# Delta rule of a two-layer decoder: decays from running sums spread by transfers, and blocks of 14 inverted as two of 7

## The edit

- The gates of eight sequences of all heads are turned into log decays, and TensorE forms their running sums once per batch of eight sequences, in both layouts. The sums by rows go to DRAM (`decays`), and for each unit a transfer spreads four of them over 112 partitions.
- Log beta minus the running sum of the column's token (`start_dve_bias`) is added to the spread sums by GpSimd, with a minimum with 0, one small operation per sequence. ScalarE takes the exponential of this, which contains beta, and GpSimd multiplies it by one mask (`minus_upto`, -1 up to and with the diagonal). `N0` and `QG` both use this product; its sign is taken back in `norm_w`.
- The product by `upto` of every unit, its bank and the waits on it are gone; TensorE's `keys(a, 4)` moves to its place.
- A block of 14 is inverted as two of 7 at once, in the free dimensions, and the two are joined by two further products and reductions. The calls of `rows` are spread anew.
- SyncE issues `joined` of a head just before its `spread`, and several weights share one semaphore.

```diff
-    k.beta_decay = k.small[:, 0:8, :].rearrange("p a b -> p (a b)").rearrange("p (n h g j) -> p n h g j", n=2, g=NG, j=G)
-    k.gate_rows = k.small[:, 0:8, :].rearrange("p a b -> p (a b)").rearrange("p (n h s) -> p n h s", n=2, h=HEADS)
+    k.gate_rows = k.small[:, 0:8, :].rearrange("p a b -> p (a b)").rearrange("p (n b h s) -> p n b h s", n=2, b=2, h=HEADS)
+    k.cum_rows = [k.silu[0:BATCH * HEADS, :, :].rearrange("p a b -> p (a b)")[:, 2 * GT - (2 - b) * T:2 * GT - (1 - b) * T] for b in range(2)]
     k.gate_cols = [k.big_b[0:16, n, :] for n in (3, 5)]
     k.gamma = k.big_a[0:T, 1, :]
-    k.fade_i = p3(k.big_a[0:T, 5, :])
-    k.gam_s, k.gam_i = p3(k.big_a[0:T, 2, :]), p3(k.big_a[0:T, 3, :])
+    k.gam = [p3(k.big_a[0:T, n, :]) for n in (2, 3)]
...
-    k.NI, k.TI = (k.big_a[:, 0, n * BLOCK * BLOCK:(n + 1) * BLOCK * BLOCK] for n in range(2))
+    wide = BLOCK * (BLOCK + 1)
+    k.NI, k.TI = (k.big_a[:, 0, n * wide:(n + 1) * wide] for n in range(2))
...
+    k.cum = [p3(k.big_a[0:T, 5, :]), p3(cum[0:T, :])]
...
+    k.cum_d = nc.dram_tensor("decays", (2, HEADS, BATCH, T), F32).ap()
...
-    dve.wait_ge(s["soft_plus"], nth(b, 4, 3))
-    dve.scalar_tensor_tensor(t2[:, b], y[:, b], 0.0, t1[:, b], ALU.max, ALU.add)
-    dve.tensor_scalar(bb[:, b], bb[:, b], 1.0, None, ALU.add).then_inc(s["gates"], 1)
-    dve.wait_ge(s["gates"], nth(b, 4, 0))
-    dve.reciprocal(t1[:, b], bb[:, b]).then_inc(s["gates"], 1)
-    dve.wait_ge(s["gates"], nth(b, 4, 1))
-    dve.tensor_copy(k.gate_rows[:, 0, :, at], t1[:, b].rearrange("p s h -> p h s")).then_inc(s["gates"], 1)
+    dve.wait_ge(s["soft_plus"], nth(b, 5, 4))
+    dve.scalar_tensor_tensor(t2[:, b], y[:, b], 0.0, t1[:, b], ALU.max, ALU.add).then_inc(s["gates"], 1)
+    dve.wait_ge(s["gates"], nth(b, 3, 0))
     dve.wait_ge(s["setup_act"], 1)
-    dve.scalar_tensor_tensor(k.gate_rows[:, 1, :, at], t2[:, b].rearrange("p s h -> p h s"), -1.0,
+    dve.scalar_tensor_tensor(k.gate_rows[:, 1, b], t2[:, b].rearrange("p s h -> p h s"), -1.0,
                              k.decay[:, :].unsqueeze(2).to_broadcast([T, HEADS, BATCH]), ALU.mult, ALU.mult).then_inc(s["gates"], 1)
+
+
+def start_dve_bias(dve, k, s, b):
+
+    (y, t1, t2, bb), _, _, _, _ = start_tiles(k)
+    dve.wait_ge(s["cum_ps"], 2 * b + 1)
+    dve.scalar_tensor_tensor(k.gate_rows[:, 0, b], bb[:, b].rearrange("p s h -> p h s"), -1.0,
+                             k.ps[0:T, 6, 0:BATCH * HEADS].rearrange("p (h s) -> p h s", h=HEADS), ALU.mult, ALU.subtract).then_inc(s["gates"], 1)
+
+
+def start_pe_cum(pe, k, s, b):
+
+    pe.wait_ge(s["gates"], nth(b, 3, 1))
+    if b:
+        pe.wait_ge(s["cum_sb"], b)
+    else:
+        pe.wait_ge(s["ba_in"], 1)
+    g = k.gate_rows[:, 1, b].rearrange("p h s -> p (h s)")
+    pe.matmul(k.ps[0:T, 6, 0:BATCH * HEADS], k.upto[:, :], g, start=True, stop=True).then_inc(s["cum_ps"], 1)
+    pe.matmul(k.ps[0:BATCH * HEADS, 5, 0:T], g, k.upto[:, :], start=True, stop=True).then_inc(s["cum_ps"], 1)
+
+
+def start_act_cum(act, k, s, b):
+
+    act.wait_ge(s["cum_ps"], 2 * b + 2)
+    act.activation(k.cum_rows[b], k.ps[0:BATCH * HEADS, 5, 0:T], ACT.Copy).then_inc(s["cum_sb"], 1)
+    act.wait_ge(s["cum_sb"], b + 1)
+    act.dma_start(k.cum_d[b].rearrange("h s t -> (h s) t"), k.cum_rows[b]).then_inc(s["cum_w"], 16)
...
+    act.activation(bb[:, b], bb[:, b], ACT.Ln, bias=1.0).then_inc(s["soft_plus"], 1)
...
-def invert_row(dve, k, s, h, t):
-
-    first = (2 * (BLOCK - 1) + 1) * h + 2 * (t - 1)
+def halves_of(block):
+
+    return block.rearrange("p (e r) -> p e r", e=2)[:, :, 0:HALF * BLOCK].rearrange("p e (c m) -> p e c m", m=BLOCK)[:, :, :, 0:HALF]
+
+
+def invert_half_row(dve, k, s, h, t):
+
+    first = SMALL_DONE * h + (2 * t - 3 if t > 1 else 0)
+    N, inverse = halves_of(k.NI), halves_of(k.TI)
     if t == 1:
         dve.wait_ge(s["ni_in"], 32 * (h + 1))
         if h:
             dve.wait_ge(s["td_w"], 32 * h)
-    if first:
+            dve.wait_ge(s["tri"], first)
+        dve.tensor_copy(inverse[:, :, 0, 1], N[:, :, 0, 1]).then_inc(s["tri"], 1)
+    else:
         dve.wait_ge(s["tri"], first)
-    NI = k.NI.rearrange("p (m t) -> p t m", m=BLOCK)[:, t, 0:t]
-    TI = k.TI.rearrange("p (c m) -> p c m", c=BLOCK)
-    tmp = k.tri_tmp[:, 0:t * t].rearrange("p (c m) -> p c m", c=t)
-    dve.tensor_tensor(tmp, NI.unsqueeze(1).to_broadcast([128, t, t]), TI[:, 0:t, 0:t], ALU.mult).then_inc(s["tri"], 1)
+        tmp = k.tri_tmp[:, 0:2 * t * t].rearrange("p (e c m) -> p e c m", e=2, c=t)
+        dve.tensor_tensor(tmp, N[:, :, 0:t, t].unsqueeze(2).to_broadcast([128, 2, t, t]), inverse[:, :, 0:t, 0:t],
+                          ALU.mult).then_inc(s["tri"], 1)
+        dve.wait_ge(s["tri"], first + 1)
+        dve.tensor_reduce(inverse[:, :, 0:t, t], tmp, AXX, ALU.add).then_inc(s["tri"], 1)
+
+
+def join_halves(dve, k, s, h, part):
+
+    first = SMALL_DONE * h + 2 * HALF - 3 + 2 * part
+    N = k.NI[:, 0:BLOCK * BLOCK].rearrange("p (m t) -> p t m", m=BLOCK)
+    inverse = k.TI[:, 0:BLOCK * BLOCK].rearrange("p (c m) -> p c m", c=BLOCK)
+    shape = [128, HALF, HALF, HALF]
+    tmp = k.tri_tmp[:, 0:HALF ** 3].rearrange("p (c a b) -> p c a b", c=HALF, a=HALF)
+    between = k.tri_tmp[:, HALF ** 3:HALF ** 3 + HALF * HALF].rearrange("p (c a) -> p c a", c=HALF)
+    if part == 0:
+        rows, cols, to = inverse[:, 0:HALF, 0:HALF], N[:, HALF:, 0:HALF], between
+    else:
+        rows, cols, to = between, inverse[:, HALF:, HALF:].rearrange("p n t -> p t n"), inverse[:, 0:HALF, HALF:]
+    dve.wait_ge(s["tri"], first)
+    dve.tensor_tensor(tmp, rows.unsqueeze(2).to_broadcast(shape), cols.unsqueeze(1).to_broadcast(shape), ALU.mult).then_inc(s["tri"], 1)
     dve.wait_ge(s["tri"], first + 1)
-    dve.tensor_reduce(TI[:, 0:t, t], tmp, AXX, ALU.add).then_inc(s["tri"], 1)
+    dve.tensor_reduce(to, tmp, AXX, ALU.add).then_inc(s["tri"], 1)
...
-        elif slot == 3:
-            pe.wait_ge(s["cum"], a + 1)
-            if a:
-                pe.wait_ge(s["gamma"], a)
-            else:
-                pe.wait_ge(s["ba_in"], 1)
-            if a > AHEAD:
-                pe.wait_ge(s["On"], a - AHEAD)
-            for j, c in enumerate(PER_SEQ):
-                ins = pe.matmul(ps[0:T, 6, c], k.soft[0:T, j, :], k.upto[:, :], start=True, stop=True)
-            ins.then_inc(s["logG"], 1)
...
-        pe.wait_ge(s["gamma"], min(u + AHEAD + 1, UNITS))
...
     keys(0, 4)
+    pe.wait_ge(s["c_gdn"], 96)
+    start_pe_cum(pe, k, s, 0)
     start_pe_gates(pe, k, s, 2)
-    pe.wait_ge(s["c_gdn"], 112)
-    keys(0, 3)
     keys(1, 2)
     start_pe_gates(pe, k, s, 3)
     start_pe_tokens(pe, k, s, 2)
     start_pe_tokens(pe, k, s, 3)
-    keys(1, 3)
     keys(0, 10)
     keys(1, 4)
     keys(2, 0)
     keys(1, 10)
     keys(2, 2)
-    keys(2, 3)
+    start_pe_cum(pe, k, s, 1)
     for a in range(3, AHEAD + 1):
-        for slot in (4, 0, 3, 10, 2):
+        for slot in (4, 0, 10, 2):
...
         solve(u, "Y2")
-        keys(a, 3)
+        keys(a, 4)
         if u:
             tail(u - 1, 4)
         solve(u, "Y3")
-        keys(a, 4)
...
-            act.wait_ge(s["logG"], a + 1)
+            act.wait_ge(s["logs"], a + 1)
             if a:
-                act.wait_ge(s["gam"], 4 * a)
-            act.activation(k.gamma, ps[0:T, 6, 0:GT], ACT.Exp).then_inc(s["gamma"], 1)
+                act.wait_ge(s["gam"], a)
+            act.activation(k.gamma, k.soft[0:T, :, :].rearrange("p g t -> p (g t)"), ACT.Exp).then_inc(s["gamma"], 1)
...
-            dve.wait_ge(s["gam"], nth(a, 4, 2))
+            dve.wait_ge(s["gam"], a + 1)
...
-            dve.tensor_tensor(p3(k.N0[a % RINGS]), p3(ps[0:T, k_bank, 0:GT]), k.gam_s, ALU.mult).then_inc(s["N0"], 1)
+            dve.tensor_tensor(p3(k.N0[a % RINGS]), p3(ps[0:T, k_bank, 0:GT]), k.gam[a % 2], ALU.mult).then_inc(s["N0"], 1)
...
-            dve.tensor_tensor(p3(k.QG[a % RINGS]), p3(ps[0:T, q_bank, 0:GT]), k.gam_i, ALU.mult).then_inc(s["QG"], 1)
+            dve.tensor_tensor(p3(k.QG[a % RINGS]), p3(ps[0:T, q_bank, 0:GT]), k.gam[a % 2], ALU.mult).then_inc(s["QG"], 1)
...
-            invert_row(dve, k, s, h, t)
+            if t < HALF:
+                invert_half_row(dve, k, s, h, t)
+            else:
+                join_halves(dve, k, s, h, t - HALF)
...
+            if a == 1 and slot == 2:
+                start_dve_bias(dve, k, s, 0)
+            elif a == 1 and slot == 4:
+                keys(1, 3)
+            elif a == 3 and slot == 2:
+                start_dve_bias(dve, k, s, 1)
             if a == 1 and slot == 10:
                 start_dve_gate_in(dve, k, s, 1)
             elif a == 2 and slot == 2:
                 start_dve_gate_out(dve, k, s, 1)
             elif a == NG + 1 and slot == 3:
-                rows(0, range(1, BLOCK))
+                rows(0, range(1, HALF + 2))
                 rows_first(dve, k, s, 0)
             elif a == NG + 3 and slot == 4:
                 for part in (1, 2, 3):
                 values(0, 7)
```

(177 more changed lines are left out.)

4 lines of the change are left out of this document (1 added, 3 removed).

## The computation

```python
beta = jax.nn.sigmoid(bb)
g = -jnp.exp(A_log) * jax.nn.softplus(aa + dt_bias)
alpha = jnp.exp(g)

def step(S, inp):
    q_t, k_t, v_t, beta_t, alpha_t = inp
    S = S * alpha_t[..., None, None]
    kv = jnp.einsum('bhk,bhkv->bhv', k_t, S)
    S = S + jnp.einsum('bhk,bhv->bhkv', k_t, (v_t - kv) * beta_t[..., None])
    o_t = jnp.einsum('bhk,bhkv->bhv', q_t, S)
    return (S, o_t)
_, o = lax.scan(step, S0, (qt, kt, vt, bt, at))
```

## Where the time went without the edit

| | us |
|---|---|
| median of 3 runs (lowest to highest) | 1900.37 (1899.91 to 1904.96) |
| the profiled execution | 1900.15 |
| its span in the profile | 1898.8 |
| busy: TensorE, VectorE, ScalarE, GpSimd | 1828.3, 1196.1, 712.7, 705.9 |

### One profiled run, no edit

How to read it: one execution, slowest core, us unless ns; L and a number is a source line. 1 busy time by engine, 2 the same in 40 slices (tenths; PEclk the granted TensorE clock), 3 DMA queues, 4 the chain that set the end, 5 groups by cost and what they waited for, 6 DMA issues and landing times.

```text
span 1898.8 us, 40078 instructions
## 1 busy us (share of the span) xinstructions
PE 1828.3 (96%) x15048; PEld 1324.9 (70%) x15048; DVE 1196.1 (63%) x3307; ACT 712.7 (38%) x1883; POOL 705.9 (37%) x758
## 2 busy tenths in 40 slices
PE   7799999999889999999999999999999999999999
PEld 4467777777666666666445766666659979889698
DVE  6878788778646767767766666667665334234332
ACT  4233434343435555554001465655632212122221
POOL 4644544454215766665000267666634000000000
PEclk9899999999999999999999999999999999999999
DMA  6111111111103100100000001001040000000000
GB/s 188 29 23 21 32 17 29 21 25 16 23 13 125 37 26 26 37 26 20 1 1 1 10 20 29 20 20 30 11 178 1 1 11 1 10 1 1 10 1 10
DMA packets 94591, 52.22 MB, mean 28 GB/s; under 512 B 77256, under 2 KB 86336, under 8 KB 93632
## 3 DMA queue, kind: packets, MB, share of 16 engines
q1 hardware_dynamic: 94400, 49.65, 9.8%
HBM read 44.18 MB, written 5.45 MB: 26 GB/s over the span
## 4 chain that ended last, share of the span: by engine, by line
PE 75%; DVE 11%; issue 6%; POOL 4%; ACT 2%; SPq 1%; DMA 1%; DVEq 0%; ACTq 0%; POOLq 0%
PE ps L2536 18%; PE ps L1519 6%; PE ps L2408 5%; PE ps L1541 5%; PE ps L2067 5%; PE ps L1596 4%; PE ps L1557 4%; PE ps L1575 4%; PE ps L556 3%; PE ps L2614 3%; DVE big_b L914 3%; PE ps L686 2%; DVE big_a L507 2%; PE ps L1528 2%; PE ps L1662 2%
## 5 line engine op out<-in xcount | busy, mean ns | idle before, releaser
L1980 POOL TENSOR_TENSOR h_w<-h_w 125x336 int32<-125x336 int32 x384 | 336.3, 906 | 210.6 <-ACT h_w L1761 210.4
L1865 DVE CUSTOM_DVE_ANT_0 h_w<-ps,h_w 112x375 f32<-112x375 f32 x512 | 263.1, 543 | 0.5 <-PE ps L1519 0.2
L914 DVE SCALAR_TENSOR_TENSOR big_b<-ps,taps,big_b 128x444 f32<-128x444 f32 (+2 forms) x288 | 193.9, 673 | 67.7 <-ACT big_b L790 49.6
L1761 ACT ACTIVATE h_w<-ps 125x336 f32<-125x336 f32 x512 | 198.0, 468 | 21.6 <-PE ps L1541 21.6
L272 POOL TENSOR_TENSOR rstd<-var_eps,minus_half 112x4 f32<-112x4 f32 x12 | 12.2, 1018 | 406.5 <-DVE var_eps L259 406.5
L1541 PEld LDWEIGHTS ps<-h_w 32*125 32x125 f32 x3072 | 96.0, 183 | 62.0 <-issue 61.2
L1541 PE MATMUL ps<-h_w 32*125 32x112 f32 x3072 | 118.0, 282 | 7.7 <-DVE h_w L1865 5.0
L1874 DVE TENSOR_TENSOR h_w<-h_w,ps 128x112 f32<-128x112 f32 x128 | 34.7, 271 | 141.7 <-PE ps L1528 141.5
L1519 PE MATMUL ps<-h_w 32*112 32x375 f32 x1024 | 121.2, 519 | 0.8 <-DVE h_w L1865 0.8
L2067 PE MATMUL ps<-expert_w,big_a 128*112 128x512 f32 x256 | 113.6, 595 | 0.0
L556 PE MATMUL ps<-h_w,w 128*128 128x448 f32 x256 | 108.2, 545 | 4.7 <-ACT h_w L812 4.7
(11 more groups left out here) (357 smaller groups left out, 3848.4 us busy)
## 6 DMA issues: line engine op xcount, KB each, us to landing
h_w<-in_h SPq DMA_DIRECT2D x2, 4096.0 KB, 16.9
kq_w<-in_ctxT SPq DMA_DIRECT2D x16, 375.0 KB, 3.1
h_w<-in_ctxT SPq DMA_DIRECT2D x16, 375.0 KB, 3.2
h_w<-in_mask SPq DMA_DIRECT2D x16, 164.1 KB, 3.1
kq_w<-in_kq_w SPq DMA_DIRECT2D x8, 256.0 KB, 3.4
w<-in_vz_w SPq DMA_DIRECT2D x8, 256.0 KB, 3.5
blocks<-h_w SPq DMA_DIRECT2D x128, 12.2 KB
expert_w<-in_expert_w SPq DMA_DIRECT2D x1, 2048.0 KB
```

Source lines behind the costliest of these rows:

```text
L914: dve.scalar_tensor_tensor(p3(dst)[:, :, i:], p3(ps[:, bank, 0:GT])[:, :, 0:T - i], k.taps[:, h, n, TAPS - 1 - i:TAPS - i], p3(dst)[:, :, ...
L1761: act.activation(k.PTx[(4 * Q + r) % RING], ps[0:CK, turned_bank(Q, r), 0:NC * T], ACT.Exp).then_inc(s["exp"], 1)
L1865: dve.tensor_tensor_reduce(k.masked[r % 2], ps[0:T, score_bank(Q, r), 0:S2], k.mask_add[n % 2], -1.0, 3.0e38, ALU.add, ALU.min, k.neg_max[ ...
L1980: pool.tensor_tensor(P.bitcast(I32), P.bitcast(I32), k.mask_I[n % 2], ALU.mult).then_inc(s["weights"], 1)
```

## Measured

Run time went down by 0.70%.

The changed kernel took 1887.74 us (four runs, 1885.8 to 1888.68) against 1900.14 us before (1897.98 to 1904.96): 12.4 us less, a ratio of 0.9930 with a 95% interval from 0.9909 to 0.9951. The forecast was 1876 us, twice this gain, and the measured time lies just above the upper end of its range, 1867 to 1887 us.

What follows compares the result with a forecast made beforehand. TensorE was taken to bound the steady delta rule, and VectorE, GpSimd and latency its start. 1900.4 minus 21.6 (removed product), 1 (smaller waits) and 2 (start) gave about 1876 us, range 1867 to 1887.

Steps and rivals of the forecast that it cites:

- the product that leaves TensorE: Delta rule, steady part: removing the product of upto and soft saves 0.9 us in each of 24 units, minus 21.6 us.
- smaller waits in the steady part: Steady delta rule: less work on VectorE (about 3.4 us a head) and GpSimd buys only smaller waits, minus 1 us.
- the start: Start of the delta rule, bound by VectorE, GpSimd and latency: gains about 2 us, head 7's shorter inversion included.
- Neither bounds the steady part: Steady delta rule: VectorE and GpSimd do not set the pace, TensorE does, busy 61.84 of 63.4 us.
- 1.23 us ahead of the output product: Steady delta rule, TensorE: this wait stays, as the similarity product replaces the removed product as cover.
- the 3.4 forecast: VectorE loses about 3.4 us a head: 13 pairs of small operations become a copy, five pairs and two wider pairs.
- the second batch: Start: the second batch of decays passes through a store and a load before the third unit; unit 2 held up about 3 us.
- The first unit's `N0`: Start: N0 of unit 0, at 33.48 us before, comes some 4 us later; taps of unit 1 fill the gap.
- the forecast's own rival: SyncE's queue: spread rows behind the exchange delay GpSimd, 4 us in 7 heads, start 6 later, 1910 us; given little, slower 3%.
- the queue has more than one unit of lead: SyncE's queue: the reason given for holding the rival of late spread rows, 1910 us, unlikely.

## Afterwards

### Why half of the forecast gain came

The forecast was 24.6 us: 21.6 for the product that leaves TensorE, 1 for smaller waits in the steady part, 2 for the start. Measured were 12.4 us, and the time of 1887.74 us is just above the forecast range of 1867 to 1887. The main cause is the start: the first matrix product of `solve` came 18.3 us later (93.64 to 111.94 us), while the part from there to the cross attention became 31.4 us shorter. The start was thus missed by 20.3 us, and the rest of the delta rule, where 22.6 us were forecast, made up for 8.8 of them, with two errors of opposite sign in its own sum: the product was worth less than forecast and VectorE's shorter work more. That the result came as near as it did to the range is in part luck.

- **That TensorE sets the pace of the steady units was right, the worth of its product was not.** The forecast took the 0.88 us between the starts of neighbouring groups, 0.9 us for each of 24 units, 21.6 us. With a product of the same size put back into the changed kernel, where it occupies 0.88 us in each unit, a head of four units takes 61.13 instead of 58.55 us, 0.65 us a unit, and the kernel 14.8 us more. The rest is a handover to the next product that is 0.1 us slower without it, and a wait for VectorE of 0.48 us a head that it covers. Six such heads make 15.5 us, where the forecast had 21.6.
- **That VectorE's shorter inversion buys 1 us was wrong.** With the old inversion alone put back the kernel took 1898.77 us, 11.0 more, and a head 59.92 instead of 58.55 us. The failed step was "Neither bounds the steady part": it is an average. VectorE was busy for 82% of a head in the kernel before, but not evenly. With the old inversion it does eleven of the thirteen rows within one unit, the operation that TensorE needs comes late there, and TensorE waits 1.29 us. The forecast quoted the same wait of the kernel before, 1.23 us ahead of the output product, and said that it stays; with the new inversion it is gone, and what is left is one of 0.48 us in another unit. It went although the inversion took only 1.5 us of VectorE's time in a head, and not the 3.4 forecast. Of the 4.9 us that a head gained, 3.5 came with all the rest of the change under the old inversion, and 1.4 more with the new inversion.
- **That the start gains 2 us was wrong in sign, and it is what halved the gain.** Two waits made it. The forecast saw that the decays pass through a store and a load, and priced the second batch at about 3 us. GpSimd waited 8.6 us for it. With all sequences using the first batch's decays, so that nothing waits for the second, the first product came 7.3 us earlier (1.2 of them not by the edit) and the kernel took 1880.02 us, 7.7 less. The first unit's `N0`, forecast some 4 us later, came 6.2 us later (33.48 to 39.71). The other wait was the one of the forecast's own rival, the spread rows behind the exchange of blocks in SyncE's queue; it was priced in the seven later heads and set aside, because "the queue has more than one unit of lead". That holds in the steady part, where a unit lasts 15 us and GpSimd waits for no transfer in a whole head. In the start a unit is prepared every 5 to 8 us, while SyncE was held from 72 to 88 us by head 0's exchange. The rows of unit 6 were issued at 87.86 us, GpSimd idled for 20.0 us, and ScalarE, VectorE and TensorE ran dry behind it. Issuing the rows of units 6 and 7 ahead of the exchange, with nothing else moved, brought the first product 10.4 us forward and the kernel to 1878.59 us.
- **The two waits together are what the start lost.** With both edits, the first batch for all and the rows of units 6 and 7 ahead of the exchange, the kernel took 1871.18 us, the gains added up (16.6 against 9.2 + 7.7), and unit 0's first product came at 93.97 us, against 93.64 before the change. The time is then 29.5 us below that of the kernel before, nearly all of the 31.4 us.
- **Why the wait sits in SyncE and not in the transfer.** From the issue of unit 6's rows to GpSimd's start were 3.3 us; the other 16.8 us of its idle time passed before the issue. The Trainium skill, page "DMA: Bandwidth & Descriptors", section "Anatomy of one DMA — SWDGE (gpsimd) path", says that the DMA engines wait on no semaphore and that every such wait is taken by the issuing sequencer. The section is about transfers that GpSimd issues; the trace agrees with it for SyncE, which issued nothing between 72.2 and 78.5 us, until the inversion had ended (78.47).

What the lighter work of GpSimd is worth was not tried by itself, and is open in part. With a product of the removed size put back, a head of the changed kernel still takes 61.13 us against 63.42 before. Units in which TensorE does not wait last the same in both (15.28 and 15.29 us), so all of these 2.3 us lie in the two units of a head in which TensorE waited for VectorE before. Both parts of the change took time from VectorE: the new inversion 1.5 us a head, and the new path of the decays 1.3 us, as three small products of VectorE a head were lengthened before, each to the end of a GpSimd operation that was under way. How the 2.3 us divide between them no run shows. What the shorter first inversion is worth in the start is open too; it was read from the traces only: 5.6 us (72.89 to 78.47) against 8.4 (61.60 to 70.04), and with the old inversion put back the first product came at 112.33 us instead of 111.94, in an execution whose start was 1.8 us ahead.

### What to carry to other kernels

When data that an engine made for itself begins to come by a transfer, check the issuing queue at every stage, not in the steady part alone: the lead counted in units is worth as much as a unit lasts there, and here two transfers moved ahead of a block of waits were worth 9.2 us. An engine that is 82% busy over a period can still set the pace in the unit that carries its extra work; look for the waits for it in single units. And a removed operation is worth its slot minus the waits that it had covered and what its neighbour's handover then takes longer: here 0.65 of 0.88 us.

### What the runs showed of the hardware

- GpSimd: an operation of a tensor with two scalars over 112 x 112 elements took about 0.64 us, four of them 2.56 us, while one product of two tensors over 112 x 448 took 0.93 to 1.14 us. The four operations thus took more than twice as long as one wide operation over the same number of elements; they are of another kind, so how much of this is the splitting is not shown. GpSimd's busy time in a head fell only from 30.0 to 25.5 us.
- VectorE and GpSimd: in the kernel before, eight small products of VectorE with two inputs, in three inversions, were lengthened while a GpSimd operation was under way, and each ended within 0.04 us of that operation's end: 4 elements a partition took 0.62 us there and 0.16 us with GpSimd idle. A reduction in the same stretch was not lengthened (0.15 us).
- TensorE's granted clock fell behind idle stretches of the start, in both kernels. Before, it was 1.00 in each stretch from 40 to 60 us and 0.68 from 70 to 80 us, behind ten us in which TensorE was busy for 6.7; after the change it was 0.86 and 0.82 from 40 to 60 us, behind a stretch with 6.4 of 10 us busy, and 0.53 from 90 to 100 us. With 1.0 standing for 2.4 GHz and 0.5 for 1.2 GHz it was thus at the lower level for nearly all of the last one. Unit 0's first product took 1.76 us at 0.50 and the same group 0.93 us at 1.00; what this cost the kernel by itself was not measured.
- Eight loads of inverse blocks took SyncE 4.10 us to issue, 0.5 us each, more than the 3.3 us from the issue of the spread rows (196 KB) to their use.
